# Reordering a four-layer graph network: products in halves, wide transposes, a new tail, and one more pair turned on VectorE

**Profile.** How to read it: one execution, slowest core, us unless ns; L and a number is a source line. 1 busy time by engine, 2 the same in 40 slices (tenths; PEclk the granted TensorE clock), 3 DMA queues, 4 the chain that set the end, 5 groups by cost and what they waited for, 6 DMA issues and landing times.

```text
span 242.8 us, 7673 instructions
## 1 busy us (share of the span) xinstructions
PE 229.9 (95%) x3391; PEld 112.3 (46%) x3391; DVE 134.9 (56%) x256; ACT 64.2 (26%) x112; POOL 97.0 (40%) x99
## 2 busy tenths in 40 slices
PE   7599999999999999999999999999999999999870
PEld 7555853444353544545533443444344535355450
DVE  0257878878692546956877766877202213022663
ACT  2335632331221111113122223423212111112320
POOL 1011451598464002245274485787100042222654
PEclk9999999999999999999999999999999999999996
DMA  6997682992029378782000000110000000000023
GB/s 240 387 344 241 236 149 71 216 211 54 0 55 166 91 179 193 161 193 52 19 0 4 0 23 23 46 46 0 3 3 0 5 0 5 0 3 3 8 65 104
DMA packets 40224, 21.85 MB, mean 90 GB/s; under 512 B 19936, under 2 KB 38400, under 8 KB 40192
## 3 DMA queue, kind: packets, MB, share of 16 engines
q1 hardware_dynamic: 39296, 20.95, 34.2%
q10 hardware_dynamic: 832, 0.39, 0.6%
q0 software_dynamic: 64, 0.03, 0.1%
HBM read 19.27 MB, written 2.10 MB: 88 GB/s over the span
## 4 chain that ended last, share of the span: by engine, by line
PE 87%; DMA 3%; POOL 3%; DVE 1%; issue 1%; ACT 1%; SPq 1%; POOLq 1%; ACTq 0%
PE pt L567 67%; PE two_banks L607 14%; PE two_banks L522 4%; DMA a_rows<-in_adj_dram 3%; POOL rstd L1041 3%; PE two_banks L596 2%; ACT pt_sb L705 1%; PE two_banks L578 1%; DVE y L849 1%; DVE var_eps L855 1%; SPq L443 1%; PE two_banks L534 1%; POOLq L116 1%; POOL rstd L1097 0%; SPq L455 0%
## 5 line engine op out<-in xcount | busy, mean ns | idle before, releaser
L1041 POOL TENSOR_TENSOR rstd<-var_eps,minus_half 128x8 f32<-128x8 f32 x31 | 50.5, 1642 | 121.0 <-DVE var_eps L862 62.2
L567 PE MATMUL pt<-at,z 128*64 128x512 f32 x384 | 86.1, 595 | 0.0
L567 PE MATMUL pt<-at,xf 128*64 128x512 f32 x240 | 54.3, 595 | 0.0
L567 PEld LDWEIGHTS pt<-at,z 128*64 128x64 f32 x384 | 26.9, 137 | 50.1 <-issue 49.5
L705 ACT ACTIVATE pt_sb<-pt 128x512 f32<-128x512 f32 x31 | 18.5, 596 | 71.2 <-PE pt L567 67.6
L567 PEld LDWEIGHTS pt<-at,xf 128*64 128x64 f32 x240 | 16.7, 137 | 30.8 <-issue 30.3
L888 DVE TENSOR_TENSOR z<-two_banks,inv_sum 128x512 f32<-128x512 f32 x16 | 10.5, 685 | 36.1 <-PE two_banks L607 35.8
L567 PE MATMUL pt<-at,centred 128*64 128x512 f32 x128 | 29.2, 598 | 0.0
L814 DVE STREAM_TRANSPOSE at<-a_rows 128x512 f32<-128x512 f32 x36 | 23.2, 686 | 4.4 <-DMA a_rows<-in_adj_dram 4.3
L725 ACT ACTIVATE square<-y 128x512 f32<-128x512 f32 x23 | 14.4, 633 | 31.6 <-DVE y L849 16.5
L876 DVE TENSOR_TENSOR xf<-y,rstd 128x512 f32<-128x512 f32 x16 | 14.2, 890 | 11.2 <-POOL rstd L1041 11.2
(11 more groups left out here) (84 smaller groups left out, 208.7 us busy)
## 6 DMA issues: line engine op xcount, KB each, us to landing
a_rows<-in_adj_dram SPq DMA_DIRECT2D x5, 1024.0 KB, 8.3
a_rows<-in_adj_dram SPq DMA_DIRECT2D x20, 256.0 KB, 7.1
a_rows<-in_adj_dram SPq DMA_DIRECT2D x32, 128.0 KB, 3.4
a_rows<-in_adj_dram SPq DMA_DIRECT2D x4, 512.0 KB, 6.0
centred<-in_x_dram SPq DMA_DIRECT2D x11, 128.0 KB, 4.9
out_dram<-z SPq DMA_DIRECT2D x7, 128.0 KB, 2.6
centred<-in_x_dram SPq DMA_DIRECT2D x20, 32.0 KB, 3.0
out_dram<-z SPq DMA_DIRECT2D x20, 32.0 KB, 1.6
```

The costliest lines, as they stand in the source:

```text
L567: last = nc.tensor.matmul(pt[n % 2][g * feat:(g + 1) * feat, :], source[:, g * tiles + c, :], at[q % AT_SLOTS][:, g, c, :], start=(c == 0) ...
L1041: nc.gpsimd.tensor_tensor(cols_of(rstd, q), cols_of(var_eps, q), minus_half[:, :], ALU.pow)\
```

**Old kernel.**

| what | value |
|---|---|
| time, median of 3 runs | 243.54 us (242.89 to 245.07) |
| the profiled execution: time, span | 244.86 us, 242.8 us |
| PE busy | 229.9 us (95%) |
| DVE busy | 134.9 us (56%) |
| POOL busy | 97.0 us (40%) |
| ACT busy | 64.2 us (26%) |
| granted TensorE clock, mean | 0.99 of full speed |
| share of PE in the chain that ended last | 87% |

**Computes.**

```python
x = _layernorm(x + (A / clip(A.sum(2), 1)) @ x)                      # mean
x = _layernorm(x + (A @ x) @ W1.T)                                   # linear
# Chebyshev: d = A.sum(-1)**-0.5, L = I - d A d, T0 = I, T1 = L, T_k = 2 L T_{k-1} - T_{k-2}
x = _layernorm(x + sum(T_k @ x @ W2[k] for k in range(4)) + b2)
x = _layernorm(x + A @ (x @ W3) + b3)                                # conv
```

**Change tried.** The third mean moves from FIRST into the first section, and all sections are cut anew. Pair 3's first graph (jobs 24 to 27) is turned by VectorE and loaded in blocks. Three products are computed, copied and folded in two column halves. Folds of sections that hold only MEAN, CHEB0, CHEB1 and x steps become four 128x128 transposes into one bank. The feature and output transfers of the pairs loaded in blocks are cut in two pieces instead of four. In the last sections the orders on all engines change. The bank arithmetic, wait counts and set-up loops follow from this and are mostly left out here.

```diff
-FIRST = [(MEAN, 0), (MEAN, 1), (MEAN, 2)]
+FIRST = [(MEAN, 0), (MEAN, 1)]
 SECTIONS = [
-    ([(LINEAR, 0), (MEAN, 3)], [(LINEAR, 0), (MEAN, 3)], [((LINEAR, 0), (MEAN, 3))]),
-    ([(LINEAR, 1), (LINEAR, 2)], [(LINEAR, 1), (LINEAR, 2)], [((LINEAR, 1), (LINEAR, 2))]),
-    ([(CHEB0, 0), (LINEAR, 3)], [(CHEB0, 0), ("x", 0), (LINEAR, 3)], [((CHEB0, 0), (LINEAR, 3)), (("x", 0),)]),
+    ([(MEAN, 2), (LINEAR, 0)], [(MEAN, 2), (LINEAR, 0)], [((MEAN, 2), (LINEAR, 0))]),
+    ([(LINEAR, 1), (MEAN, 3)], [(LINEAR, 1), (MEAN, 3)], [((LINEAR, 1), (MEAN, 3))]),
+    ([(LINEAR, 2), (CHEB0, 0)], [(LINEAR, 2), ("x", 0), (CHEB0, 0)], [((LINEAR, 2), (CHEB0, 0)), (("x", 0),)]),
+    ([(CHEB0, 1), (LINEAR, 3)], [(CHEB0, 1), ("x", 1), (LINEAR, 3)], [((CHEB0, 1), (LINEAR, 3)), (("x", 1),)]),
+    ([(CHEB0, 2), (CHEB1, 0), (CHEB0, 3)], [(CHEB0, 2), (CHEB1, 0), ("x", 2), ("x", 3), (CHEB0, 3)],
+     [((CHEB0, 2), (CHEB1, 0)), (("x", 2), ("x", 3)), ((CHEB0, 3),)]),
...
-    ([(MEAN, 7), (CONV, 3)], [(MEAN, 7), (CONV, 2)], [((MEAN, 7), (CONV, 2))]),
-    ([(LINEAR, 4), (LINEAR, 5)], [(LINEAR, 4), (CONV, 3), (LINEAR, 5)], [((LINEAR, 4), (LINEAR, 5)), ((CONV, 3),)]),
-    ([(LINEAR, 6), (LINEAR, 7)], [(LINEAR, 6), (LINEAR, 7)], [((LINEAR, 6), (LINEAR, 7))]),
-    ([(CHEB0, 4), (CHEB0, 5)], [(CHEB0, 4), ("x", 4), ("x", 5), (CHEB0, 5)],
-     [((CHEB0, 4), (CHEB0, 5)), (("x", 4), ("x", 5))]),
+    ([(MEAN, 7), (LINEAR, 4)], [(MEAN, 7), (CONV, 3), (LINEAR, 4)], [((MEAN, 7), (CONV, 3)), ((LINEAR, 4),)]),
+    ([(LINEAR, 5), (LINEAR, 6)], [(LINEAR, 5), (LINEAR, 6)], [((LINEAR, 5), (LINEAR, 6))]),
+    ([(LINEAR, 7), (CHEB0, 4), (CHEB0, 5)], [(LINEAR, 7), (CHEB0, 4), ("x", 4), ("x", 5), (CHEB0, 5)],
+     [((LINEAR, 7), (CHEB0, 4)), (("x", 4), ("x", 5)), ((CHEB0, 5),)]),
...
-    ([(CONV, 5), (CHEB2, 7)], [(CONV, 4), (CHEB2, 7), (CONV, 5)], [((CONV, 4),), ((CHEB2, 7),), ((CONV, 5),)]),
+    ([(CONV, 5), (CHEB2, 7)], [(CHEB2, 7), (CONV, 4), (CONV, 5)], [((CHEB2, 7),), ((CONV, 4),), ((CONV, 5),)]),
     ([(CONV, 6)], [(CONV, 6)], [((CONV, 6),)]),
 ]
+PLAIN = [use for _, uses, _ in SECTIONS if all(step in (MEAN, CHEB0, CHEB1, "x") for step, _ in uses) for use in uses]
+HALVED = [(LINEAR, 0), (MEAN, 3), (LINEAR, 6)]
-EARLY = 28
+EARLY = 24
-JOBS_IN = [0, 1, 3, 5, 8, 5, 2, 3, 3, 2] + [0] * 11
+JOBS_IN = [0, 1, 2, 3, 6, 4, 4, 4, 3, 3, 2] + [0] * 10
...
 # TensorE, product
+                if (s, q) in HALVED:
+                    for h in range(2):
+                        if h == 1:
+                            pe.wait_ge(pt_copied, parts_before(n))
+                        half = slice(h * nodes // 2, (h + 1) * nodes // 2)
+                        for c in range(tiles):
...
+                            for g in range(2):
+                                last = nc.tensor.matmul(pt[(n + h) % 2][g * feat:(g + 1) * feat, half],
+                                                        source[:, g * tiles + c, :],
+                                                        at[q % AT_SLOTS][:, g, c, half],
+                                                        start=(c == 0), stop=(c == tiles - 1))
+                        last.then_inc(product_done, 1)
+                    return
...
 # TensorE, fold
+                if use in PLAIN:
+                    wait_banks(pe, use)
+                    pe.wait_ge(pt_copied, product_count(s, q))
+                    for t in all_tiles:
+                        last = nc.tensor.transpose(plain_bank(use)[:, t * P:(t + 1) * P],
+                                                   rows_t_of(s, q)[:, t * P:(t + 1) * P], ident[:, :])
...
 # TensorE, the sections
-            for products, uses, _ in SECTIONS:
+            for n, (products, uses, _) in enumerate(SECTIONS):
                 for step in products:
                     product(*step)
+                if n == len(SECTIONS) - 1:
+                    last_product(*LAST, 0)
...
-            for h in range(2):
-                last_product(*LAST, h)
-            for h in range(2):
-                last_fold(*LAST, h)
+            last_fold(*LAST, 0)
+            last_product(*LAST, 1)
+            last_fold(*LAST, 1)
...
 # ScalarE, copy_pt
+                if (s, q) in HALVED:
+                    wait_read(act, s, q)
+                    for h in range(2):
+                        act.wait_ge(product_done, product_count(s, q) - 1 + h)
+                        half = slice(h * nodes // 2, (h + 1) * nodes // 2)
+                        bank = pt[(PRODUCTS.index((s, q)) + h) % 2]
+                        nc.scalar.activation(rows_t_of(s, q)[:, half], bank[:, half], ACT.Copy).then_inc(pt_copied, 1)
+                    return
...
 # VectorE, set-up
-            take_turned(24)
-            take_turned(26)
-            for job in range(EARLY, FIRST_LATER):
+            for job in range(EARLY, EARLY + tiles):
                 turn(job)
-            add_mean(2)
             normalise(MEAN, 1)
-            sum_squares(MEAN, 2)
-            normalise(MEAN, 2)
+            for job in range(EARLY + tiles, FIRST_LATER):
+                turn(job)
...
 # VectorE, the last section
+                if n == len(SECTIONS) - 1:
+                    add_residual(*norms[0])
+                    last_residual(*LAST, 0)
+                    sum_squares(*norms[0])
+                    normalise(CONV, norms[0][1] - 1)
+                    last_variance(*LAST, 0)
+                    last_residual(*LAST, 1)
+                    normalise(*norms[0])
+                    continue
...
+            last_normalise(*LAST, 0)
             last_variance(*LAST, 1)
-            for h in range(2):
-                last_normalise(*LAST, h)
+            last_normalise(*LAST, 1)
```

More of the change, by code:

```diff
@@ new lines @@
+    ([(CHEB1, 1), (CHEB2, 0)], [(CHEB1, 1), (CHEB2, 0)], [((CHEB1, 1),), ((CHEB2, 0),)]),
+    ([(CHEB1, 2), (CHEB2, 1)], [(CHEB1, 2), (CHEB2, 1)], [((CHEB1, 2),), ((CHEB2, 1),)]),
+    ([(CHEB1, 3), (CHEB2, 2)], [(CHEB1, 3), (CHEB2, 2)], [((CHEB1, 3),), ((CHEB2, 2),)]),
+    ([(CONV, 0), (CHEB2, 3)], [(CONV, 0), (CHEB2, 3)], [((CONV, 0),), ((CHEB2, 3),)]),
+    ([(MEAN, 4), (CONV, 1)], [(MEAN, 4)], [((MEAN, 4),)]),
+    ([(MEAN, 5), (CONV, 2)], [(MEAN, 5), (CONV, 1)], [((MEAN, 5), (CONV, 1))]),
@@ new lines @@
+    ([(MEAN, 6), (CONV, 3)], [(MEAN, 6), (CONV, 2)], [((MEAN, 6), (CONV, 2))]),
+    ([(MEAN, 7), (LINEAR, 4)], [(MEAN, 7), (CONV, 3), (LINEAR, 4)], [((MEAN, 7), (CONV, 3)), ((LINEAR, 4),)]),
+    ([(LINEAR, 5), (LINEAR, 6)], [(LINEAR, 5), (LINEAR, 6)], [((LINEAR, 5), (LINEAR, 6))]),
+    ([(LINEAR, 7), (CHEB0, 4), (CHEB0, 5)], [(LINEAR, 7), (CHEB0, 4), ("x", 4), ("x", 5), (CHEB0, 5)],
+     [((LINEAR, 7), (CHEB0, 4)), (("x", 4), ("x", 5)), ((CHEB0, 5),)]),
+    ([(CHEB0, 6), (CHEB1, 4), (CHEB0, 7)], [(CHEB0, 6), (CHEB1, 4), ("x", 6), ("x", 7), (CHEB0, 7)],
+     [((CHEB0, 6), (CHEB1, 4)), (("x", 6), ("x", 7)), ((CHEB0, 7),)]),
@@ L67 @@
 X_USES = [use for _, uses, _ in SECTIONS for use in uses if use[0] == "x"]
-PASSING = [step for step in PRODUCTS if step[0] not in (CHEB0, CHEB1)]
-EARLY = 28
+ASIDE = (CHEB2, 7)
+PASSING = [step for step in PRODUCTS if step[0] not in (CHEB0, CHEB1) and step != ASIDE]
+EARLY = 24
 FIRST_LATER = 32
 IN_HALVES = 48
-JOBS_IN = [0, 1, 3, 5, 8, 5, 2, 3, 3, 2] + [0] * 11
+JOBS_IN = [0, 1, 2, 3, 6, 4, 4, 4, 3, 3, 2] + [0] * 10
 JOBS = [list(range(FIRST_LATER + sum(JOBS_IN[:k]), FIRST_LATER + sum(JOBS_IN[:k + 1]))) for k in range(len(SECTIONS))]
@@ L84 @@
     SINGLES += [("w1", 0)] if q == 1 else []
-    SINGLES += [use] + [("job", job) for job in range(8 * q + 11, min(8 * q + 16, EARLY))]
+    SINGLES += [use] + [("job", job) for job in range(8 * q + 11, 8 * q + 16)]
 HALVES = [("half", 0), ("half", 1)]
@@ L219, in resnorm_kernel, with parts_before @@
         biased_done = sem("biased_done")
+        def parts_before(n):
+            return sum(2 if step in HALVED else 1 for step in PRODUCTS[:n])
         def product_count(s, q):
-            return PRODUCTS.index((s, q)) + 1
+            return parts_before(PRODUCTS.index((s, q)) + 1)
         def norm_count(s, q):
@@ L276, in rows_t_of @@
                 return power_t[s][q % SLOTS]
+            if (s, q) == ASIDE:
+                return x_t[0]
             return pt_sb[PASSING.index((s, q)) % ROWS_T]
@@ L299, in unit_of, with pair_of, plain_bank @@
             return next(unit for unit in UNITS if use in unit)
+        def pair_of(unit):
+            return ((len(SINGLES) + 1) // 2 + UNITS.index(unit)) % PAIRS_OF_BANKS
         def banks_of(use):
             unit = unit_of(use)
-            both = two_banks[(len(SINGLES) // 2 + UNITS.index(unit)) % PAIRS_OF_BANKS]
+            both = two_banks[pair_of(unit)]
             own = slice(unit.index(use) * nodes // 2, (unit.index(use) + 1) * nodes // 2)
             return both[:, :].rearrange("p (b c) -> p b c", b=2)[:, :, own]
+        def plain_bank(use):
+            unit = unit_of(use)
+            both = two_banks[pair_of(unit)]
```

(99 more changed lines are left out.)

20 lines of the change are left out of this document (4 added, 16 removed).

**Forecast.** The prediction took TensorE, 95% busy, to bound the kernel. Gains of 2.1 + 0.6 + 0.3 + 1.2 = 4.2 us, less about 1.2 us of waiting, left net 3.0 us: 240.5 us, range 238.4 to 242.8.

**Effect.** The kernel now needs 2.7% more time.

| | before | changed |
|---|---|---|
| time, median | 243.21 us (242.76 to 245.07, 4 runs) | 249.45 us (248.8 to 250.75, 4 runs) |
| the profiled execution: time, span | 244.86 us, 242.8 us | 249.79 us, 248.0 us |
| ratio to before | | 1.0274, 95% interval 1.0214 to 1.0335 |

The change makes the kernel 6.2 us slower.

A forecast was written before the change was run, and what follows sets the result against it.

The forecast's parts named there:

- the sum: Whole kernel: gains 2.1 + 0.6 + 0.3 + 1.2 = 4.2 us, less about 1.2 us of TensorE waiting, net 3.0 us.
- TensorE's chain runs without a gap: TensorE, 95% busy, has no gap until the last sections, so less work or a shorter tail there saves time.
- The 2.1 us of transposes on VectorE: Jobs 24 to 27: sixteen transposes leave TensorE, saving 2.1 us; VectorE pays four stream transposes instead of two copies, early on.
- The wait at CHEB0 5: LINEAR 5 has one 7 us section before CHEB0 5 needs it; TensorE was expected to wait about 1.2 us.
- The tail: Last sections: normalisation about 2 us earlier, TensorE ending about 1.5 us earlier; GpSimd and VectorE give some back, gain 1.2 us.
- the halves and wide transposes: Three section-ending products in column halves gain 0.6 us in all; wide transposes replacing small folds may give 0.3 us.
- The other side: VectorE and GpSimd late at third mean's normalisation, LINEAR 1 and 3: about 2 us each, 6 us more, 246.5 us; slower 0.08.

**Why the prediction was wrong.**

The prediction was 240.5 us, 3 us faster; the change cost 6.2 us (243.21 to 249.45 us, ratio 1.0274). The main cause is where the loads of instructions fall in TensorE's stream: TensorE stands still in three CHEB2 folds, 3.38 us in all, while the profile shows no wait for data.

**What the sum left out.** The prediction took it that TensorE's chain runs without a gap, so that work taken off TensorE is time gained. Its sum priced matmuls, copies and data waits, and took TensorE's instructions as always there. That step failed. The change removes 491 of TensorE's 6,916 records (matmuls, weight loads, semaphore instructions) and reorders the rest, so the loads of 16 KB by which the program reaches TensorE fall elsewhere in the stream. In the changed kernel three of them begin inside a fold of 320 short records in 2.5 us, and TensorE stands still for 0.91, 1.17 and 1.30 us, 3.38 of the 5.2 us by which the profiled execution is longer; before, no fold in the middle pauses.

Four runs show that it is the place. With 192 idle instructions put into early products the three pauses went: the stretch with them took 138.02 us and not 141.70, and the ratio to before fell to 1.008 (245.96 us). With 256 in the same products they came back at the same matmuls, 3.55 us in all, the stretch took 141.86 us, and the ratio was 1.0231 (247.87 us). With the transposes of one graph back on TensorE the same step of 64 idle instructions took the three pauses away as well (246.26 against 248.78 us). Over the whole kernel the place is worth less than over that stretch: with 192 the tail is 1.60 us longer than with 256, as a pause of 1.18 us stands there, and the two kernels differ by 1.9 us in the medians of all runs and by 1.5%, 3.7 us, in the ratios.

The 6,425 records of the changed kernel come in 25 such loads, 257 to a load. Before the three pauses TensorE has started 2,241, 3,009 and 5,313 records: 768 and 2,304 apart, which is 3 and 9 times 256. The traces of the changed kernel, of its five variants and of the kernel before with 80 idle instructions hold 17 such pauses. Each comes when 193 records and a whole multiple of 256 have started, and each ends 2.2 to 2.8 us after a load has begun. Where such a place is passed without a pause, its load (load n for the place 193 + 256 n) had begun at least 2.4 us earlier. So, as an estimate from these traces, a load costs what is missing of these 2.2 to 2.8 us when short matmuls bring TensorE to the place sooner, and nothing when the place lies among long matmuls. This also fits the kernel before with 80 idle instructions, where three or four pauses were expected and one of 0.5 us came, without measurable time (ratio 1.002): at the three folds that were to pause the loads had begun 2.9 to 3.3 us earlier. What passes between landing and going on is not shown: in the changed kernel each of the three loads has landed 0.1 to 0.4 us before the pause begins, and TensorE goes on 1.25 to 1.6 us after the landing.

The Trainium skill, page "Runtime: NRT & Kernel Launch", section "Instruction fetch mechanics", says that instructions arrive in 16 KiB blocks of 256 and that crossing into the next block is mostly hidden. The trace agrees on the size; on the cost the measurement decides, since three crossings cost 3.4 us here.

**The 2.1 us of transposes on VectorE.** The transposes of four jobs did leave TensorE, but the prediction took the price on VectorE as nothing, "early on, where it seems to have room". That step failed on the load: fetched in blocks, the first graph of pair 3 and the one behind it landed late, the latter at 39.66 us, where the kernel before started to turn it at 35.27. VectorE waited 1.89 us for it with the third mean behind it in its queue. ScalarE, with the squares of that mean ahead of its next copy, released PSUM late, and TensorE waited 2.29 us inside MEAN 3, the mean product of pair 3. The timeline of the changed kernel shows the row of it (all engines, 32 to 48 us):

```profile
39.68 2.49 DVE L892 STREAM_TRANSPOSE at<-a_rows 128x512 f32<-128x512 f32 x4 [1.89 <-DMA a_rows<-in_adj_dram]
...
44.65 1.35 ACT L804 ACTIVATE square<-y 128x512 f32<-128x512 f32 x2 [6.37 <-DVE y L917]
...
45.91 0.58 ACT L781 ACTIVATE pt_sb<-pt 128x512 f32<-128x512 f32 x1
...
46.54 1.73 PE L597 MATMUL pt<-at,centred 128*64 128x256 f32 x14 [2.29 <-ACT pt_sb L781]
```

ScalarE sits idle for 6.37 us until the mean is there, and only then copies what TensorE had finished at 42.4. With that graph back on TensorE the wait fell to 0.2 us and the kernel took 248.78 us against 249.45; with the three pauses away as well it took 246.26 us against 245.96 with the graph on VectorE. So the term measured about zero and not 2.1 us. Both kernels with the graph on TensorE have one more pause for a load, 1.2 us behind MEAN 3; what the move is worth without it stays open.

**The wait at CHEB0 5.** The prediction expected TensorE to wait about 1.2 us for the scaled features of LINEAR 5. The wait was 1.01 us in the changed kernel and 1.02 or 1.03 us in its five variants. VectorE finishes the scaled LINEAR 4 late (the multiply at 162.64) and that of LINEAR 5 with it:

```profile
162.64 0.69 DVE L961 TENSOR_TENSOR z<-xf,d 128x512 f32<-128x512 f32 x1
...
167.87 0.69 DVE L961 TENSOR_TENSOR z<-xf,d 128x512 f32<-128x512 f32 x1
```

This step held.

**The tail.** Predicted were 1.2 us; 0.47 us came in the profiled executions. The last CHEB2 normalisation did come 1.65 us earlier (2 us predicted), but TensorE ended only 0.77 us earlier (1.5 us predicted), since the fold of CONV 6, which before filled a wait of TensorE, now stands between the two halves of the last product. Powers on GpSimd, one of them 2.0 us long, took the rest. For the halves and wide transposes, 0.9 us in the prediction, there is only what is left over at the start, about 0.5 us; no run took them alone.

**The other side.** The prediction's strongest way to a slower kernel was late norm chains at the third mean and at LINEAR 1 and 3, with 246.5 us. The third mean was late, but through a load of adjacency rows, and it held TensorE in MEAN 3; LINEAR 1 and 3 never held it.

**What stays open.** The first product of the profiled changed kernel ended 1.58 us later than before, in part at half the clock. With more warm-up the clock held there and the time didn't fall (250.38 us). The late start comes and goes with the execution: with 256 idle instructions further on, the first product ended at 14.18 us and not at 17.93, and this makes nearly all of the 3.76 us by which CHEB1 1 starts earlier (75.75 and 79.51 us). Why the second graph lands later in some executions no run shows. The kernel with 192 idle instructions still has a ratio of 1.008; its trace holds a wait of 2.9 us in MEAN 3, 1.0 us at CHEB0 5 and a pause of 1.2 us in the tail.

**What to carry to other kernels.**

In a kernel of thousands of short TensorE instructions, a pause that the profile puts down to no wait, in the middle of equal matmuls, may be the program itself arriving late. Test it by adding idle instructions ahead of it: if the pause moves, and comes back when 256 have been added, it is the place in the stream, and a comparison of two orders must be made at more than one place before either is called better. And when work moves to an engine that "has room", follow its input too: here another layout of one load delayed everything queued behind it on two engines.

**What was not expected of the hardware.**

- Adding 192 instructions that do nothing made the changed kernel 3.5 us faster (249.45 to 245.96 us); with 256 it took 247.87 us.
- A load of instructions took about 1.1 us in the trace (205.23 to 206.35), and TensorE resumed 1.6 us after it had landed.
- All 17 pauses of this kind, in seven kernels, come when 193 records and a whole multiple of 256 have started on TensorE.
- The granted clock fell to 1.2 GHz for 3.4 us after TensorE had stood still for 2.9 us at the start of the changed kernel, and, in the variant with more warm-up, for as long after a wait of 2.2 us in MEAN 3. In the kernel with 192 idle instructions a wait of 2.9 us at the same place was followed by no fall.
